# A decoder layer on eight cores: six constants set by another engine, and all loads and steps in a new order

## The chip, the cores and the metric

The kernel runs on the eight cores of one Trainium2 chip. Each core computes four of the 32 samples, and no core speaks to another. The metric is device time in microseconds (us) of the slowest core, as the median over runs.

A core has TensorE (PE: matmuls and transposes, into eight banks of PSUM), VectorE (DVE), ScalarE (ACT), GpSimd (POOL) and SyncE (SP), which issues all loads and stores. Each engine works through its own queue in order and waits on semaphores; an instruction that waits holds all behind it on its engine.

## The reference

One decoder layer over x (32 samples of 256 tokens by 256 features) and a context of 77 tokens, all in float32:

```python
x = x + self_attention(layernorm(x))            # 16 heads, rotary embedding
x = x + cross_attention(layernorm(x), context)  # 16 heads, 77 keys
x = x + ffn(layernorm(x))
# ffn: six nodes, 8 heads each
...
q = ew[c, 0] * (nodes[in_q] @ We[eq] + be[eq])
k = ew[c, 1] * (nodes[in_k] @ We[ek] + be[ek])
v = ew[c, 2] * (nodes[in_v] @ We[ev] + be[ev])
o = _mha(q, k, v, Wq[c], Wk[c], Wv[c], Wo[c])
nodes[c] = act_w[c] * o + q
...
# the last node goes through a layer norm with gain and shift
```

So a sample passes through eight stages of attention: self (stage 0), cross (1) and the six nodes (2 to 7).

## The kernel before

Samples go through in two pairs, 0 with 1, then 2 with 3. The work is cut into some 1,700 steps, and one string, ORDER, lists them all. Each engine runs through that list and issues the steps that are its own, so the string sets the order of each engine's queue. A step reads KIND, then sample, stage, group and half: `MX0.0.3.1` is the maximum of sample 0, stage 0, head group 3, second half. What follows an @ is the first PSUM bank of a step on TensorE: four banks for S and ST, one or two for the others. A step waits on semaphores for its inputs and for the readers of the banks it takes over.

The steps that the texts below name:

- Loads, on SyncE: LOADX (a sample), LOADC (a context), LW0 (self weights, their bias and two rotary tables), LW1 (the small scale and bias vectors ew_c, aw_c, be_c), LW2 (w_out and a bias row read into all 128 partitions), LW3 (cross weights with their bias row), LW4 and LW5 (the node weights, 1536 KB each), LW6 (three more such rows), LU (the units of weights that are to be multiplied with each other, 512 KB each).
- Set-up, once for all samples: PM and PK deal the tables back (TensorE, then ScalarE), WP deals weights back (VectorE), FU multiplies two weights (TensorE) and FE scales the product (VectorE), FB, BT, NB and RB carry biases through weights (TensorE) and BR, BE, NBE, RE keep them (VectorE), SR spreads a bias (VectorE), SC scales node weights on ScalarE: SC0 to SC2 wait for LW4, SC3 to SC5 for LW5, all of them for LW1. HE scales or copies a unit on GpSimd.
- A stage: LNS, LNP, LNN (layer norm, on VectorE, GpSimd, VectorE), TR and TRE (transpose and its copy on ScalarE), Q, QB, K, V (TensorE) and their copies QI, KI, QH, KH, VE (ScalarE). In self attention the rotary embedding comes between: QC, KC (GpSimd) and QS, KS (VectorE, a shuffle, a product and a sum). S is the scores (TensorE); MX takes row maxima on VectorE, of the first half from PSUM, of the second from the copy CP of ScalarE; NM splits the maxima (GpSimd), MT transposes them (TensorE), MR copies them (ScalarE). ST computes the scores once more, transposed, with the maxima taken off (TensorE), EX is the exponential (ScalarE), PV multiplies with the values and PS with ones (TensorE), RC and NR normalize (ScalarE, VectorE), OA and OB project (TensorE), XA, XB and NE add up.
- The end of a sample: FA, LNS, LNP, LNN, FX, STORE.

In the kernel before, six larger constants (v_half, neg_max and cross_k of both slots) are set by VectorE at the start, before it takes x_tok; TensorE waits for all constants of VectorE and for the identity matrix of GpSimd. The order list begins so:

```
LOADX0 LOADC1 LW0 LU4 LNS0.0 LW2 LNP0.0 LNN0.0 LW6 TR0.0@0 TRE0.0 LOADX1 LW3 PM0@2 WP0 Q0.0@0 PK0 SR0 LW1 QB0.0 K0.0@2
QI0.0 QC0.0 LOADC0 LW5 FU4@0 QS0.0 RB0@3 LU7 LNS1.0 KI0.0 LW4 V0.0@1 KC0.0 RE0 VE0.0 LNP1.0 KS0.0 XB0.0 WP1 KH0.0
```

## Time and profile before

| what | us |
|---|---|
| median of two runs | 655.48 (653.92 and 657.04) |
| the profiled execution, its own time | 658.15 |
| its slowest core, first to last instruction (core 2) | 656.4 |
| its fastest cores (0 and 3) | 646.1 |
| TensorE busy on core 2 | 599.6 (91% of the span) |
| VectorE, ScalarE, GpSimd busy on core 2 | 417.2, 377.0, 90.5 |
| loaded and stored by core 2 | 17.32 MB |

A busy share is a mean over stages with different limits, and matmuls are pipelined, so that a busy TensorE need not be at its peak. The granted clock is given as a share of 2.4 GHz: 0.50 over a window is 1.2 GHz throughout. An idle time is shown with what ended it.

### The profile page before, as it was taken

What the parts mean: (1) busy time and instruction counts of PE and PEld (TensorE: products, weight loads), DVE (VectorE), ACT (ScalarE), POOL (GpSimd) and SP (SyncE); (2) the same over time, 40 slices, a digit from 0 to 9 for tenths busy, and PEclk for the clock granted to TensorE, in tenths of its full rate; (3) what the DMA queues carried; (4) which work ended last, traced back from release to release, by engine and by line L of the source; (5) the groups of instructions that cost most, each with busy time, mean ns of one, the idle gap of its engine ahead of it and who ended that gap; (6) DMA issues with size and microseconds to landing.
All of it is one profiled execution on the core that took longest, in us unless ns stands there. A gap on an engine that the chain in (4) does not pass through costs nothing.

```text
span 656.4 us, 21200 instructions; the slowest of 8 cores (646.1 to 656.4 us)
## 1 busy us (share of the span) xinstructions
PE 599.6 (91%) x9230; PEld 355.5 (54%) x9230; DVE 417.2 (64%) x766; ACT 377.0 (57%) x651; POOL 90.5 (14%) x210
## 2 busy tenths in 40 slices
...
DMA packets 10028, 17.32 MB, mean 26 GB/s; under 512 B 2512, under 2 KB 5712, under 8 KB 9808
## 3 DMA queue, kind: packets, MB, share of 16 engines
...
q14 instruction: 18, 0.15, 0.1%
...
## 4 chain that ended last, share of the span: by engine, by line
PE 74%; DVE 11%; ACT 6%; issue 3%; SPq 3%; DMA 2%; POOL 1%; DVEq 0%; POOLq 0%; ACTq 0%
PE banks L1189 36%; PE banks L1195 35%; DVE row_max L1134 5%; ACT probs L924 4%; SPq L691 2%; DMA be_c<-in_be 2%; PE banks L1391 1%; PE banks L1334 1%; ACT late_scores L908 1%; ACT w_n L806 0%; DVE v_full L1108 0%; DVE context_t L1158 0%; DVE v_full L1111 0%; POOL inv_std L751 0%; DVE n_tok L1100 0%
## 5 line engine op out<-in xcount | busy, mean ns | idle before, releaser
L924 ACT ACTIVATE probs<-banks 128x1024 f32<-128x1024 f32 (+1 forms) x160 | 146.3, 936 | 68.5 <-PE banks L1189 65.3
L1134 DVE TENSOR_REDUCE row_max<-banks 128x4 f32<-128x1024 f32 (+1 forms) x80 | 90.1, 1136 | 67.8 <-PE banks L1189 66.8
L908 ACT ACTIVATE late_scores<-banks 128x1024 f32<-128x1024 f32 x64 | 65.3, 1024 | 52.9 <-PE banks L1189 42.7
L1189 PE MATMUL banks<-q_heads,k_heads 32*128 32x256 f32 (+1 forms) x1152 | 84.7, 403 | 10.6 <-ACT probs L924 5.7
L1189 PE MATMUL banks<-k_heads,q_heads 32*128 32x256 f32 (+1 forms) x1152 | 83.5, 409 | 8.2 <-DVE row_max L1134 3.5
L1134 DVE TENSOR_REDUCE row_max<-late_scores 128x4 f32<-128x1024 f32 x64 | 77.1, 1210 | 2.4 <-ACT late_scores L908 2.3
L781 POOL TENSOR_TENSOR neg_max<-row_max,zeros 128x8 fp32r<-128x8 f32 (+1 forms) x72 | 18.9, 263 | 418.7 <-DVE row_max L1134 418.6
L1189 PEld LDWEIGHTS banks<-q_heads,k_heads 32*128 32x128 f32 (+1 forms) x1152 | 51.9, 182 | 40.5 <-issue 18.0
L1189 PEld LDWEIGHTS banks<-k_heads,q_heads 32*128 32x128 f32 x1152 | 55.2, 195 | 34.1 <-issue 18.0
L1189 PE MATMUL banks<-probs,v_full 128*32 128x256 f32 x768 | 51.2, 383 | 2.1 <-issue 1.6
L1167 DVE TENSOR_TENSOR n_tok<-probs 128x512 f32<-128x512 f32 x48 | 34.2, 712 | 27.7 <-PE banks L1189 17.8
L1167 DVE TENSOR_TENSOR pair_sums<-probs 128x512 f32<-128x512 f32 x48 | 34.7, 723 | 21.0 <-ACT probs L924 19.0
L1195 PE MATMUL banks<-edge_t,w_n 128*32 128x256 f32 x768 | 47.5, 381 | 0.4 <-ACT edge_t L960 0.2
L1195 PE MATMUL banks<-node_t,w_n 128*32 128x256 f32 x768 | 46.5, 380 | 0.6 <-ACT late_scores L908 0.2
L1189 PE MATMUL banks<-max_rows,pick_max 8*128 8x512 f32 (+1 forms) x320 | 46.9, 562 | 0.0
L1195 PE MATMUL banks<-context_t,w_n 128*32 128x256 f32 x640 | 42.2, 380 | 0.0
L1195 PE MATMUL banks<-h_t,w_n 128*32 128x256 f32 x640 | 39.0, 388 | 0.0
L1195 PE MATMUL banks<-w_n,node_t 128*32 128x256 f32 x640 | 38.4, 380 | 0.2 <-ACT probs L924 0.2
L1189 PEld LDWEIGHTS banks<-probs,v_full 128*32 128x32 f32 x768 | 21.8, 109 | 24.9 <-issue 13.5
L1195 PEld LDWEIGHTS banks<-node_t,w_n 128*32 128x32 f32 x768 | 25.7, 110 | 17.3 <-issue 3.0
L1195 PEld LDWEIGHTS banks<-edge_t,w_n 128*32 128x32 f32 x768 | 24.8, 109 | 17.6 <-issue 4.1
L1155 DVE TENSOR_TENSOR probs<-banks,context_t 128x256 f32<-128x256 f32 x48 | 20.2, 422 | 19.6 <-ACT context_t L947 19.0
...
## 6 DMA issues: line engine op xcount, KB each, us to landing
...
```

The source lines that it names most:

```text
L691: sp.dma_start(dst, src).then_inc(sem[f"w_loaded{a[1]}"], 16)
L781: done(pool.tensor_tensor(high, negated, zero, ALU.add), "max_split", (a, "high"))
L908: done(act.activation(late_scores[s][:, :, :], psum[:, b0:b0 + 2, :], ACT.Copy), "scores_copied", a)
L924: done(act.activation(probs_of(b, j, g, p)[0:rows, :, 0:kt, :] .rearrange("p c k t -> p c (k t)"), psum[0:rows, b0:b0 + 2, 0:kt * T], ACT. ...
L1134: done(dve.reduce_max(maxima, scores, AX_X, negate=True), "max_taken", a)
L1155: done(dve.tensor_tensor(product, sums, inverse, ALU.mult), "newton_in", (a, "product"))
L1167: done(dve.tensor_tensor(added(s, p), both[:, :, 0, :], both[:, :, 1, :], ALU.add), "tiles_added", a)
L1189: return nc.tensor.matmul(bank_ap, lhs, rhs, start=start, stop=stop, **kw)
L1195: last = nc.tensor.matmul(out_ap[r:min(r + ROWS, rows), :], lhs[:, r:min(r + ROWS, rows)], rhs, start=start, stop=stop, skip_group_check=True)
L1334: last = nc.tensor.transpose(bank_of(a)[:, d * T + q * P:d * T + (q + 1) * P], n_tok[s][:, q, d * P:(d + 1) * P], ident[:, :])
L1391: last = nc.tensor.transpose(bank_of(a)[:, q * P:(q + 1) * P], neg_max[s][:, q, :].bitcast(F32), ident[:, :])
```

## The change

The six constants are set by GpSimd, after the identity matrix; GpSimd, ScalarE and TensorE wait for them by a count of GpSimd's own, and VectorE does not set them any more. ORDER is written anew, with the same steps: 37 on SyncE, 566 on TensorE, 445 on VectorE, 528 on ScalarE, 116 on GpSimd, before and now. No step does other work than before. The core of the diff (of the string, the first lines and the end):

```diff
-CONSTS = 5 + 3 * SLOTS + 10
+CONSTS = 5 + 10
+POOL_CONSTS = 2 + 3 * SLOTS
...
-LOADX0 LOADC1 LW0 LU4 LNS0.0 LW2 LNP0.0 LNN0.0 LW6 TR0.0@0 TRE0.0 LOADX1 LW3 PM0@2 WP0 Q0.0@0 PK0 SR0 LW1 QB0.0 K0.0@2
+LOADX0 LW0 LOADC0 LOADX1 LNS0.0 LU4 LW3 LNP0.0 LNN0.0 TR0.0@0 LW1 TRE0.0 PM0@2 SR0 WP0 LW2 V0.0@0 PK0 LNS1.0 LW6
+Q0.0@2 LNP1.0 VE0.0 QB0.0 LNN1.0 LU7 K0.0@0 LW4 QI0.0 QC0.0 LOADC1 TR1.0@2 LW5 FU4@3 QS0.0 TRE1.0 Q1.0@2 FE4 KI0.0
...
-PS2.7.1 RC2.7.1 FA3 OB2.7.0 NR2.7.1 LNS3.7 OB2.7.1 FA2 LNP3.7 LNN3.7 LNS2.7 FX3 LNP2.7 LNN2.7 STORE3 FX2 STORE2
+PA2.7.1.0 LNP3.7 RC2.7.0 PV2.7.1@3 PA2.7.1.1 NR2.7.0 PS2.7.1 RC2.7.1 LNN3.7 OB2.7.0 NR2.7.1 FX3 OB2.7.1 STORE3 FA2
+LNS2.7 LNN2.7 LNP2.7 FX2 STORE2
...
             pool.affine_select(out=ident[:, :], in_=ident[:, :], compare_op=ALU.not_equal, fill=1.0,
                                base=0, pattern=[[-1, P]], channel_multiplier=1).then_inc(consts_p, 1)
+            for s in range(SLOTS):
+                pool.memset(v_half[s][:, :, :, :], 1.0).then_inc(consts_p, 1)
+                pool.memset(neg_max[s][:, :, :].bitcast(F32), 0.0).then_inc(consts_p, 1)
+                pool.memset(cross_k[s][:, :, :], 0.0).then_inc(consts_p, 1)
+            pool.wait_ge(consts_p, POOL_CONSTS)
             pool.wait_ge(consts_v, CONSTS)
...
             act.preload_act_table_set("natural_log_exp_and_others")
+            act.wait_ge(consts_p, POOL_CONSTS)
             act.wait_ge(consts_v, CONSTS)
...
-            for s in range(SLOTS):
-                dve.memset(v_half[s][:, :, :, :], 1.0).then_inc(consts_v, 1)
-                dve.memset(neg_max[s][:, :, :].bitcast(F32), 0.0).then_inc(consts_v, 1)
-                dve.memset(cross_k[s][:, :, :], 0.0).then_inc(consts_v, 1)
...
-            pe.wait_ge(consts_p, 2)
+            pe.wait_ge(consts_p, POOL_CONSTS)
```

Three places in the queues. First TensorE, from the first projections of sample 0 to its first scores (h_t0 and h_t1 are the normed inputs of samples 0 and 1; w_qk with a count of 32 is Q, QB and K; node_t0 is FU4; w_out with spread_b is RB0; k_heads with q_heads is S; the trace counts two records for each of these matmuls). Before:

```order
L1195 MATMUL banks<-h_t0,w_qk 32x256 x32
L1189 MATMUL banks<-node_t0 128x256 x4
L1189 MATMUL banks<-w_out,spread_b 128x256 x2
L1195 MATMUL banks<-w_qkv,h_t0 32x256 x16
L1189 MATMUL banks<-b_x,back_16 128x4
L1189 MATMUL banks<-k_heads0,q_heads0 128x256 x16
L1195 MATMUL banks<-c_t0,w_xqk 32x77 x16
L1334 MATMUL banks<-ident,n_tok1 128x128 x4
L1189 MATMUL banks<-k_heads0,q_heads0 128x256 x8
L1195 MATMUL banks<-w_qkv,h_t1 32x256 x16
```

Now:

```order
L1196 MATMUL banks<-w_qkv,h_t0 32x256 x16
L1196 MATMUL banks<-h_t0,w_qk 32x256 x32
L1335 MATMUL banks<-ident,n_tok1 128x128 x4
L1190 MATMUL banks<-node_t0 128x256 x4
L1196 MATMUL banks<-h_t1,w_qk 32x256 x16
L1196 MATMUL banks<-w_qkv,h_t1 32x256 x16
L1196 MATMUL banks<-h_t1,w_qk 32x256 x16
L1190 MATMUL banks<-w_out,spread_b 128x256 x2
L1190 MATMUL banks<-k_heads0,q_heads0 128x256 x16
L1190 MATMUL banks<-b_x,back_16 128x4
```

V0.0 stands ahead of Q0.0, and the transposes, Q, V and K of sample 1 stand ahead of RB0 and the first scores; the cross keys (c_t0) went behind.

Second ScalarE, from the first key heads (KH0.0) to the second or third copy of scores (late_scores0 is CP, w_n with ew_c or aw_c and be_q is SC, b_xqk is PK1). Before:

```order
L866 ACTIVATE k_heads0<-v_full0,parity 128x2x256 x2
L818 ACTIVATE b_xqk<-banks 128x4
L908 ACTIVATE late_scores0<-banks 128x1024
L831 ACTIVATE cross_k0<-banks,b_xqk 128x77 x2
L812 ACTIVATE h_t1<-banks 128x512
L908 ACTIVATE late_scores0<-banks 128x1024
L895 ACTIVATE v_half1<-banks 128x16x16 x2
L802 ACTIVATE be_q<-be_c,ew_c 128x2
L806 ACTIVATE w_n<-w_n,ew_c 128x512
L806 ACTIVATE w_n<-w_n,aw_c 128x512
L908 ACTIVATE late_scores0<-banks 128x1024
```

Now:

```order
L867 ACTIVATE k_heads0<-v_full0,parity 128x2x256 x2
L845 ACTIVATE n_tok1<-banks,b_qk 128x256 x2
L909 ACTIVATE late_scores0<-banks 128x1024
L803 ACTIVATE be_q<-be_c,ew_c 128x2
L807 ACTIVATE w_n<-w_n,ew_c 128x512
L807 ACTIVATE w_n<-w_n,aw_c 128x512
L819 ACTIVATE b_xqk<-banks 128x4
L909 ACTIVATE late_scores0<-banks 128x1024
L807 ACTIVATE w_n<-w_n,aw_c 128x512
L909 ACTIVATE late_scores0<-banks 128x1024
```

SC2, which waits for LW4, stands behind the first copy of scores and ahead of PK1 and of the second copy; before, two copies stood ahead of the first SC (SC5, which waits for LW5), and PK1 ahead of both.

Third TensorE in the middle, where samples 2 and 3 (slots 0 and 1) are in self attention (w_qkv,h_t1 is V3.0, c_t0 is K2.1, neg_max0 is MT2.0, q_heads0 first is ST). Before:

```order
L1189 MATMUL banks<-k_heads0,q_heads0 128x256 x8
L1195 MATMUL banks<-h_t1,w_qk 32x256 x16
L1195 MATMUL banks<-w_qkv,h_t1 32x256 x16
L1189 MATMUL banks<-k_heads0,q_heads0 128x256 x8
L1195 MATMUL banks<-c_t0,w_xqk 32x77 x16
L1189 MATMUL banks<-k_heads1,q_heads1 128x256 x16
L1391 MATMUL banks<-ident,neg_max0 128x128 x2
L1189 MATMUL banks<-q_heads0,k_heads0 128x256 x8
L1189 MATMUL banks<-max_rows0,pick_max 128x512 x4
```

Now:

```order
L1190 MATMUL banks<-k_heads0,q_heads0 128x256 x8
L1196 MATMUL banks<-c_t0,w_xqk 32x77 x16
L1196 MATMUL banks<-w_qkv,h_t1 32x256 x16
L1190 MATMUL banks<-k_heads1,q_heads1 128x256 x8
L1392 MATMUL banks<-ident,neg_max0 128x128 x2
L1190 MATMUL banks<-q_heads0,k_heads0 128x256 x8
L1190 MATMUL banks<-max_rows0,pick_max 128x512 x4
L1190 MATMUL banks<-k_heads1,q_heads1 128x256 x16
```

V3.0 stands behind K2.1, and MT2.0 stands behind the first scores of sample 3 where it stood behind the first two.

In the loads, LW3 and LW1 go ahead of LW2 and LW6, LOADX1 ahead of LU4, and LW4 ahead of LW5. At the end of VectorE's queue, LNN3.7 and FX3 stand ahead of the last sample's FA2.

## Rows read from the trace of the kernel before

**Rows 1.** Spans and granted clock of two of the eight cores.

```profile
core 0: 646.1 us, clock 0.982
core 2: 656.4 us, clock 0.971
```

**Rows 2.** Core 2: window, length, busy PE, PEld, DVE, ACT, POOL; clock, DMA, GB/s.

```profile
0.00:33.00 33.00, 16.97 (x138) 9.60 (x142) 16.90 (x51) 6.54 (x14) 6.79 (x13) 0.92 0.74 165
33.00:60.00 27.00, 24.15 (x302) 15.15 (x294) 17.98 (x32) 20.24 (x35) 6.36 (x13) 0.90 0.53 182
120.00:340.00 220.00, 215.96 (x3554) 127.84 (x3554) 139.35 (x228) 133.39 (x229) 25.91 (x65) 1.00 0.01 4
340.00:435.00 95.00, 78.17 (x1120) 43.68 (x1116) 63.73 (x133) 56.97 (x100) 19.80 (x42) 0.89 0.03 7
```

**Rows 3.** TensorE on core 2, first 48 us: start, duration, line, operation, idle before.

```profile
11.55 2.06 PE L1189 MATMUL banks<-dealt_tables,back 128*128 128x512 f32 x2
13.54 5.67 PE L1195 MATMUL banks<-h_t,w_qk 128*32 128x256 f32 x64
19.14 1.99 PE L1189 MATMUL banks<-node_t 128*128 128x256 f32 x8
28.54 0.56 PE L1189 MATMUL banks<-b_x,back 128*128 128x4 f32 x2 [4.69 <-DMA row_out<-in_xbo]
32.45 2.09 PE L1189 MATMUL banks<-k_heads,q_heads 32*128 32x256 f32 x16 [1.33 <-DVE w_n L996]
40.33 1.15 PE L1189 MATMUL banks<-k_heads,q_heads 32*128 32x256 f32 x16
41.40 3.66 PE L1195 MATMUL banks<-h_t,w_qk 128*32 128x256 f32 x64
47.78 0.41 PE L1391 MATMUL banks<-ident,neg_max 128*128 128x128 f32 x2
```

**Rows 4.** A window of 20 us on core 2, with the granted clock (columns of rows 2).

```profile
20.00:40.00 20.00, 13.98 (x157) 9.13 (x158) 12.44 (x20) 5.81 (x12) 5.60 (x7) 0.74 0.86 245
```

**Rows 5.** VectorE and ScalarE on core 2 in the first 48 us.

```profile
23.75 0.72 DVE L1108 STREAM_SHUFFLE v_full<-n_tok 128x512 f32<-128x512 f32 x1
25.23 1.64 DVE L1118 TENSOR_TENSOR v_full<-v_full,pair_sums 128x512 f32<-128x512 f32 x1
26.90 1.33 ACT L866 ACTIVATE k_heads<-v_full,parity 128x512 f32<-128x512 f32 x2 [2.32 <-DVE v_full L1118]
31.65 0.75 DVE L996 TENSOR_SCALAR w_n<-banks,ew_c 128x512 f32<-128x512 f32 x1 [2.14 <-DMA be_c<-in_be]
```

**Rows 6.** Windows with DMA rates (last column, GB/s): two of core 2, one of core 0.

```profile
0.00:34.00 34.00, 17.97 (x150) 10.31 (x150) 17.90 (x51) 6.54 (x14) 7.67 (x14) 0.91 0.75 168
34.00:36.00 2.00, 2.00 (x42) 1.32 (x35) 1.56 (x3) 1.23 (x2) 0.39 (x1) 0.50 0.91 301
0.00:28.00 28.00, 16.59 (x148) 10.10 (x150) 17.84 (x51) 6.42 (x14) 7.95 (x14) 0.97 0.80 231
```

**Rows 7.** The first transpose of the maxima on core 0.

```profile
40.63 0.41 PE L1391 MATMUL banks<-ident,neg_max 128*128 128x128 f32 x2
```

**Rows 8.** Constants on GpSimd and VectorE, core 2.

```profile
0.72 0.20 POOL L1464 MEMSET ident<- 128x128 f32 x1 [0.29 <-POOLq L1585]
1.10 0.70 DVE L1487 MEMSET v_half<- 128x768 f32 x1
```

**Rows 9.** The middle: TensorE and VectorE of core 2, then TensorE of core 0.

```profile
363.30 3.80 PE L1189 MATMUL banks<-k_heads,q_heads 32*128 32x256 f32 x32 [2.82 <-ACT k_heads L866]
365.45 1.23 DVE L1134 TENSOR_REDUCE row_max<-banks 128x4 f32<-128x1024 f32 x1 [1.46 <-PE banks L1189]
357.56 3.47 PE L1189 MATMUL banks<-k_heads,q_heads 32*128 32x256 f32 x32 [2.84 <-ACT k_heads L866]
```

**Rows 10.** VectorE at the end, core 2.

```profile
649.74 0.87 DVE L1089 SCALAR_TENSOR_TENSOR node_t<-node_t,moments,gain 128x256 f32<-128x256 f32 x2
651.60 0.85 DVE L1184 SCALAR_TENSOR_TENSOR x_tok<-node_t,inv_std,x_tok 128x256 f32<-128x256 f32 x2
```

More of the change, by code:

```diff
@@ L237 @@
 ORDER = """
-LOADX0 LOADC1 LW0 LU4 LNS0.0 LW2 LNP0.0 LNN0.0 LW6 TR0.0@0 TRE0.0 LOADX1 LW3 PM0@2 WP0 Q0.0@0 PK0 SR0 LW1 QB0.0 K0.0@2
-QI0.0 QC0.0 LOADC0 LW5 FU4@0 QS0.0 RB0@3 LU7 LNS1.0 KI0.0 LW4 V0.0@1 KC0.0 RE0 VE0.0 LNP1.0 KS0.0 XB0.0 WP1 KH0.0
-PM1@1 LOADX2 S0.0.3@4 PK1 FE4 LNN1.0 S0.0.0@0 MX0.0.3.0 XB1.0 CP0.0.0 MX0.0.0.0 K0.1@4 KI0.1 TR1.0@5 MX0.0.0.1
-S0.0.1@0 TRE1.0 V1.0@5 MX0.0.1.0 NM0.0.0 CP0.0.1 MX0.0.1.1 S0.0.2@0 VE1.0 SR1 SC5 NM0.0.1 Q1.0@5 MX0.0.2.0 CP0.0.2
-QB1.0 QI1.0 K1.0@4 MX0.0.2.1 LU8 CP0.0.3 NM0.0.2 FB0@5 QC1.0 SC4 MX0.0.3.1 FU7@6 QS1.0 SC3 NM0.0.3 MT0.0@7 MR0.0
@@ L358 @@
-PS2.7.1 RC2.7.1 FA3 OB2.7.0 NR2.7.1 LNS3.7 OB2.7.1 FA2 LNP3.7 LNN3.7 LNS2.7 FX3 LNP2.7 LNN2.7 STORE3 FX2 STORE2
+LOADX0 LW0 LOADC0 LOADX1 LNS0.0 LU4 LW3 LNP0.0 LNN0.0 TR0.0@0 LW1 TRE0.0 PM0@2 SR0 WP0 LW2 V0.0@0 PK0 LNS1.0 LW6
+Q0.0@2 LNP1.0 VE0.0 QB0.0 LNN1.0 LU7 K0.0@0 LW4 QI0.0 QC0.0 LOADC1 TR1.0@2 LW5 FU4@3 QS0.0 TRE1.0 Q1.0@2 FE4 KI0.0
+QB1.0 WP1 KC0.0 V1.0@0 QI1.0 KS0.0 QC1.0 K1.0@2 LU8 VE1.0 QS1.0 KH0.0 RB0@0 S0.0.1@4 RE0 KI1.0 SR1 XB0.0 S0.0.0@0
+MX0.0.1.0 KC1.0 LOADX2 CP0.0.0 MX0.0.0.0 PM1@4 XB1.0 SC2 MX0.0.0.1 S0.0.2@0 PK1 FB0@5 KS1.0 NM0.0.0 CP0.0.1 RB1@4 SC0
```

230 lines of the change are left out of this document (115 added, 115 removed).

## The prediction

> **What bounds the kernel now.** I read the page's busy shares first, then the cores [rows 1], the busy time by stage, and the timeline of each engine where a stage has idle time. TensorE is busy for 599.6 of 656.4 us on core 2, so what can be won is its idle time and the time that it spends at half clock. By stage [rows 2]: the first 33 us hold 16.0 us without TensorE; 33 to 60 hold 2.9, the 220 us from 120 to 340 only 4.0; 340 to 435, where samples 2 and 3 start, hold 16.8. The clock is below full in the first two stages (0.92, 0.90) and in the middle (0.89). A new order can win in the start, the middle and the last few us; in the rest there is little to win and something to lose.
>
> The start: TensorE stops ahead of 28.54 for 4.69 us, for a bias row that comes late [rows 3]; in the 20 us around that stop the granted clock is 0.74 on the mean [rows 4]. Between the levels 0.50 and 1.00 this is 10.4 us at 1.2 GHz. VectorE has the key heads of sample 0 ready for ScalarE at 26.9, but then waits until 31.65 for be_c to scale FE4 [rows 5], and the second half of the first scores, S0.0.1, starts behind it at 32.45 [rows 3]. So at the start the loads set the time: in 34 us core 2 gets 168 GB/s, in the next two 301; core 0 gets 231 over its first 28 us [rows 6]. This difference stays to the end: core 0 comes to its first transposed maxima (MT0.0) at 40.63 and core 2 at 47.78, and they end at 646.1 and 656.4 [rows 1, 3, 7]. MT0.0 is my mark for the start.
>
> **The change part by part, on core 2.**
>
> *Constants.* One memset of v_half takes VectorE 0.70 us [rows 8]; the other two of a slot have fewer elements (0.2 to 0.3 each by proportion), so some 2.3 us leave VectorE. GpSimd takes 0.20 for 128 elements [rows 8]; its price for 768 is not shown: at VectorE's speed 2.3 us in all, in proportion to its own row 2.3 / 0.70 x 768 / 128 x 0.20 = 3.9 us. It follows the identity matrix and ends by about 5 us. TensorE's first work waits for the self weights until 11.55 [rows 3], and the layer norm of sample 0 is done well ahead of that: 0 us, with about 3 us of cover; each us that GpSimd needs beyond that would cost one.
>
> *First projections.* LOADC goes behind the weights, which come perhaps 0.5 us earlier. PM0 (2.06) then Q0, QB0 and K0: 5.67 us partly at half clock, 3.66 at full [rows 3]; V0 with half as many matmuls 1.8. From 10.9 TensorE gets to 13.0 with PM0, to 20.5 with V0, Q0 and K0, to 23.0 with the transposes of sample 1 and FU4 (1.99 [rows 3]), and to 28.5 with Q1, K1 and V1 (3.66 + 1.83). These now fill the 4.69 us stop. RB0 makes it 29.5.
>
> *LW1 ahead.* All loads up to LW1 are 3.39 MB by their shapes: at 168 GB/s 20.2 us, at a rate of 132 (below the mean, as loads ramp up) 25.7; I take 22. Then FE4 (0.75), WP1 (1.07 in proportion, one large copy) and KS0 need no wait for be_c. KS0 takes from 23.75 to 26.87 in the trace, 3.1 us with its last sum at 1.64 beside an operation of GpSimd, or 2.2 if that took 0.72 as the shuffle does [rows 5]; KH0 1.33. S0.0.1 begins at 29.5 to 32. The Trainium skill, SBUF — State Buffer, section "SBUF: two separate sides", has a VectorE operation with two SBUF inputs and a GpSimd operation that reads SBUF lock each other out; the 1.64 agrees with it, and by it every product that the new order sets beside GpSimd's would lose some 0.9 us.
>
> *To MT0.0.* VectorE has eight maxima (1.23 each [rows 9], 9.8 us, less one that starts under the scores), the keys of sample 1 (2.2), a few copies and a split of maxima (1.7): MT0.0 at about 43.6 if nothing else waits. But ScalarE now meets SC2 behind its first copy of scores, and SC2 waits for LW4. Everything issued up to LW4 is 6.28 MB: 5.71 MB are in at 34 us (34 times 168), the rest at 301 by 35.9 [rows 6]. ScalarE reaches SC2 near 33, so it stands some 3 us; behind it wait PK1, whose bank RB1 takes over, and the second copy of scores, which VectorE's maxima need. I take MT0.0 at 46.5, bounds 43.6 (no wait) and 48.5 (wait and nothing overlapped). It was 47.78, and ahead of it TensorE now does RB1, FU8 and the first scores of sample 1 as well, which stood behind: 1.0 (half of FU4) + 1.99 + 1.15 [rows 3] = 4.1. The gain is 47.8 + 4.1 - 46.5 = 5.4; I take **5**, bounds 3.3 and 8.3. On core 0, where LW4 is in by 27.4 (6.28 MB at 231) and nothing stands at SC2, MT0.0 at 42.6 against 40.6 + 4.1 gives only about 2: what was late there was less.
>
> *The middle.* TensorE waits 2.82 us for the key heads of sample 2 ahead of S3.0, on core 0 2.84 as well, and VectorE 1.46 for the scores that follow [rows 9]. The new order puts V3 (1.83) behind K2.1 and into that gap, and MT2.0 ahead of the second scores of sample 3. But the keys themselves are made by VectorE and ScalarE, full there, no sooner: filled by 1.83, the wait largely comes back as another one. I take **-2**, bounds 0 and -4.5.
>
> *The end.* LNN3.7 and FX3 (0.87 + 0.85 [rows 10]) leave the chain that ends last, behind the last projection: -1.7, less up to 0.7 for the last sum's place behind them: **-1**.
>
> *All the rest* (some 500 us, 4.0 us of idle time in the longest stage): 0, bounds ±3. Steps that now fill gaps early are missing later, and pieces of work are the same in number and kind.
>
> Sum: -5 - 2 - 1 = -8: 656.4 becomes 648.4, and the profiled execution's own 658.15 becomes 650.1. The median of the runs, 655.48, is 2.7 below that execution, whose slowest core got its loads late; there a start as on core 0 wins less, so I take 7 off: **648.5 us**, own range 645 to 653.
>
> **The rivals.**
>
> *The clock drops again.* Half clock came with the stop of 4.69 us [rows 3, 4]. Now nothing is waited for there, but the wait at SC2 leaves TensorE without work near 33 to 37, a new stop of nearly that size, since Q, K and V of sample 1, which stood there at 41.40 [rows 3], are already done. A second stretch of 8 us at 1.2 GHz, an estimate from the 10.4, with half of it bound by TensorE costs 4: 652.5. For it: VectorE, and not TensorE, sets the pace there. Against: small pieces (RB1, FU8, S1) lie in it. Chance 0.20. By the Trainium skill, TensorE: Matmul & The Clock Gate, section "What's actually happening", the half rate is the default and activity releases it; the 0.74 after the stop agrees, and by that rule this rival is the one to fear.
>
> *Slower: LW4 lands late.* Before, only SC5 and its fellows stood behind the node weights, with two copies of scores ahead; now SC2 holds up ScalarE's second copy. At 132 GB/s, LW4 lands at 47.6; VectorE's remaining maxima (6 x 1.23), a copy and the wait of TensorE move MT0.0 to about 58, past 51.9 (47.8 + 4.1), and half the clock is lost for some us more. From LW4 at about 41 on nothing is won. With -3 from middle and end: 656.4 + 6 + 2 - 3 = 661. Against: no core of this trace was that slow (the slowest had 6.28 MB by 35.9). Chance 0.12.
>
> *More is won.* LW4 is there in time, as on core 0, TensorE keeps its clock, and the late cores catch up in the middle, where the clock of 0.89 [rows 2] has 20 us at half level in 95, some 4 to 5 us to give back: -8.3 - 4.5 - 1.7, 640.5 against the median. For it: fewer idle stretches. Against: the gap on keys is on both cores alike. Chance 0.16.
>
> **How the numbers follow.** The forecast has 0.52, the half clock 0.20, the late load 0.12, the larger gain 0.16. The range leaves about half of the larger gain and half of the late load out, 0.14 in all: 639 to 659. 2% (13.1 us, about what a measurement of this kernel can tell from no change) bounds "faster" at 642.4 and "slower" at 668.6: faster 0.15 (nearly all of the larger gain), same 0.82, slower 0.03 (the tail of the late load).
>
> **What the changed profile would show.** Start right: no wait of VectorE for be_c, TensorE busy from 13 to 29, clock above 0.9 from 20 to 40, MT0.0 at about 46.5 on the late cores and 42.6 on the early, SC2 ended by LW4 after about 3 us. Middle right: V3 inside the wait for the keys of sample 2, and another wait of over 1 us near it. End right: LNN3.7 and FX3 before the last FA2. Constants right: TensorE's first matmul not ended by GpSimd. The forecast is wrong if LW4 lands behind 41, if the steady stages lose more than 3 us to steps moved out of them, or if GpSimd's constants take over 8 us.

## The result, and the profile after

| | before | changed |
|---|---|---|
| median of the runs, us | 657.34 (18 runs) | 664.66 (19 runs) |
| lowest and highest, us | 653.27, 669.43 | 660.24, 681.57 |
| the profiled execution, its own time, us | 658.15 | 663.08 |
| the slowest core in it, us | 656.4 | 661.3 |

The ratio is 1.0095, 95% interval 1.0068 to 1.0122: the change makes the kernel slower by about 1%, within the 2% that bounds "same". The forecast was 648.5 us, range 639 to 659: wrong in size and in sign. (Disturbed runs are left out of every ratio, not of the medians; in one set of four kernels, with e9, e12, e13 and e14, the kernel before was disturbed on that chip, so these four have a trace and no ratio.)

Lines after are those of before plus one. The cores of the changed kernel, span and granted clock, against [rows 1]:

```profile
core 0: 661.3 us, clock 0.972
core 1: 649.9 us, clock 0.979
core 2: 657.9 us, clock 0.972
```

Core 0 was among the fastest and is now the slowest. Its stages, with the columns of [rows 2]:

```profile
0.00:33.00 33.00, 21.23 (x248) 12.11 (x248) 19.89 (x51) 9.08 (x20) 10.25 (x20) 1.00 0.75 163
33.00:60.00 27.00, 21.07 (x199) 14.64 (x195) 18.65 (x31) 16.53 (x28) 5.47 (x15) 0.87 0.65 223
...
340.00:435.00 95.00, 75.59 (x1100) 42.44 (x1096) 65.10 (x134) 56.02 (x97) 20.84 (x42) 0.88 0.03 10
```

TensorE is busy for 4.3 us more in the first 33 us than it was on core 2, for 3.1 less in the next 27, and for 2.6 less in the middle (340 to 435), at a clock that is no better there (0.88 and 0.89). Core 0 itself was busy for 21.59, 24.14 and 78.25 us in these stages before, so it is busy for less in all three. To see where the time went on all cores, I took the start of each sample's transposes of its normed input (TR, with sample and stage) as marks, and the median of each mark over the eight cores of each profiled execution; a stretch is the difference of two such medians:

| stretch | before, us | changed, us | difference |
|---|---|---|---|
| to TR1.2 | 147.4 | 147.3 | -0.1 |
| TR1.2 to TR2.0, steady stages | 176.1 | 177.3 | +1.2 |
| TR2.0 to TR3.0 | 22.0 | 22.7 | +0.7 |
| TR3.0 to TR2.1, samples 2 and 3 start | 43.7 | 47.6 | +3.9 |
| TR2.1 to TR3.2 | 50.1 | 54.3 | +4.2 |
| TR3.2 to the end | 209.4 | 208.1 | -1.3 |

Differences of medians need not fit any one core. By the means over the eight cores they are +0.4, +1.1, +1.2, +2.1, +3.3 and -1.4, 6.6 us in all; the ratio of the runs makes 6.2 us of the 655.48. By either count nothing was won by TR1.2, some 2 us are lost in the steady stages, and most of the loss lies between 345 and 450 us. I go through it in that order.

**The start.** On core 0, TensorE from 20 us to MT0.0 (as [rows 3]; the last row is MT0.0), and ScalarE:

```profile
27.86 0.92 PE L1190 MATMUL banks<-w_out,spread_b 128*128 128x256 f32 x3
...
30.73 0.38 PE L1190 MATMUL banks<-w_out,spread_b 128*128 128x256 f32 x1 [1.96 <-issue]
...
41.40 2.07 PE L1190 MATMUL banks<-w_x,spread_b 128*128 128x256 f32 x4 [4.36 <-ACT b_xqk L819]
43.27 3.62 PE L1190 MATMUL banks<-node_t 128*128 128x256 f32 x8
...
51.77 0.44 PE L1392 MATMUL banks<-ident,neg_max 128*128 128x128 f32 x2
```

```profile
39.77 0.29 ACT L803 ACTIVATE be_q<-be_c,ew_c 128x2 f32<-128x2 f32 x1 [5.64 <-DMA w_n<-in_wo_p]
```

Work runs on to 28.8 without the stop of 4.69 [rows 3], as forecast. But two new waits come. First, w_out with spread_b (RB0) is cut after three of its four matmuls: 1.96 us of "issue", which is time in which the engine waited for nothing that the profile shows. Second, SC2 on ScalarE stands 5.64 us for LW4 (w_n from in_wo_p), and RB1 on TensorE behind it 4.36 us for the bank that PK1 (b_xqk) has to empty. Behind that stop node_t takes 3.62 us where it took 1.99 [rows 3]: half clock. MT0.0 is at 51.77 here; on core 1, with no stop and with LW4 in time, at 40.69. SC2 waits on cores 0, 5 and 7 alone (5.64, 4.20 and 1.32 us).

The cut is at the 443rd instruction of TensorE in the trace (matmuls, weight loads and waits counted), and it is there on cores 0, 2, 4 and 6 (6.32 us on core 2) and on none of the odd ones. The DMA queues of cores 2 and 1 between 16 and 26 us (queue, kind, packets, MB, share of 16 engines) show the difference:

```profile
q1 hardware_dynamic: 1037, 1.06, 71.4%
```

```profile
q1 hardware_dynamic: 1934, 2.90, 97.1%
q8 instruction: 1, 0.02, 0.6%
```

On core 1 a packet of instructions came in this time; on core 2, and on 0, 4 and 6, none did, and TensorE went on only when one had come at 27 to 30 us. In the kernel before, TensorE reaches its 443rd instruction at 31 to 39 us and never waits for it. By the Trainium skill, Runtime: NRT & Kernel Launch, section "Instruction fetch mechanics", an engine's instructions come in blocks of 16 KiB through a DMA queue of its own, and the cost of crossing a block's boundary is "mostly hidden". The packets agree (0.02 MB each); the 6.32 us, beside the loads of these first 30 us, does not.

**What the start won was work done ahead.** TensorE of core 1, before and then after (window, length, busy PE with count, and so on):

```profile
0.00:85.00 85.00, 67.37 (x731) 41.80 (x732) 57.14 (x119) 41.24 (x72) 16.87 (x38) 0.96 0.53 148
85.00:155.00 70.00, 66.60 (x1006) 39.04 (x1009) 42.67 (x108) 38.74 (x76) 22.17 (x29) 1.00 0.11 33
```

```profile
0.00:85.00 85.00, 73.05 (x870) 47.89 (x870) 62.04 (x128) 43.41 (x76) 22.21 (x49) 1.00 0.51 154
85.00:155.00 70.00, 62.48 (x926) 34.94 (x926) 39.43 (x96) 38.93 (x76) 20.98 (x24) 0.95 0.08 26
```

5.7 us more TensorE work is done by 85 us, and 4.1 us less in the next 70. Over the eight cores the medians are 67.8 and 70.9 us, then 67.0 and 63.0: +3.1 and -4.0. The pieces that filled the start had filled the gaps of the stages behind it. By this reading TR1.2 comes no sooner, with or without the two waits of the start; e2, e8, e18 and e19 below put it to the test.

**The middle.** TensorE of core 0 where samples 2 and 3 start, against [rows 9], then VectorE:

```profile
362.23 1.91 PE L1196 MATMUL banks<-w_qkv,h_t 128*32 128x256 f32 x32
367.28 1.31 PE L1190 MATMUL banks<-k_heads,q_heads 32*128 32x256 f32 x16 [3.15 <-ACT k_heads L867]
368.52 0.69 PE L1392 MATMUL banks<-ident,neg_max 128*128 128x128 f32 x2
369.68 2.09 PE L1190 MATMUL banks<-q_heads,k_heads 32*128 32x256 f32 x16 [0.47 <-ACT max_rows L912]
...
371.98 1.92 PE L1190 MATMUL banks<-k_heads,q_heads 32*128 32x256 f32 x16
375.25 2.09 PE L1190 MATMUL banks<-k_heads,q_heads 32*128 32x256 f32 x16 [1.35 <-DVE row_max L1135]
...
383.98 0.44 PE L1392 MATMUL banks<-ident,neg_max 128*128 128x128 f32 x2
```

```profile
370.57 1.22 DVE L1135 TENSOR_REDUCE row_max<-late_scores 128x4 f32<-128x1024 f32 x1 [0.72 <-ACT late_scores L909]
373.97 1.23 DVE L1135 TENSOR_REDUCE row_max<-banks 128x4 f32<-128x1024 f32 x1 [2.17 <-PE banks L1190]
...
377.41 1.22 DVE L1135 TENSOR_REDUCE row_max<-banks 128x4 f32<-128x1024 f32 x1 [1.09 <-PE banks L1190]
```

V3 (362.23) stands ahead of the wait as forecast, and the wait for the key heads is 3.15 where it was 2.84. Behind it the scores of sample 3 come one group at a time: the second group (371.98) is put behind ST2.0.0 and takes the first group's banks, VectorE gets nothing for 0.72, 2.17 and 1.09 us, and TensorE waits for the maxima in turn (1.35). The granted clock falls with it. Three windows of core 0 after, one of the start and two of the middle, then the two of the middle before, at the same steps (the columns of [rows 2]):

```profile
20.00:40.00 20.00, 13.67 (x178) 8.54 (x170) 15.24 (x23) 6.14 (x14) 8.07 (x8) 1.00 0.86 221
360.00:380.00 20.00, 14.91 (x200) 9.92 (x190) 15.65 (x22) 10.51 (x17) 3.98 (x12) 0.74 0.01 2
420.00:440.00 20.00, 15.77 (x174) 7.46 (x178) 9.83 (x27) 8.72 (x19) 3.17 (x7) 0.66 0.01 2
```

```profile
355.00:375.00 20.00, 14.96 (x228) 10.55 (x231) 16.25 (x25) 13.91 (x21) 4.54 (x13) 0.91 0.05 15
410.00:430.00 20.00, 16.79 (x218) 8.03 (x222) 11.29 (x33) 10.62 (x24) 3.05 (x7) 0.83 0.01 2
```

From 20 to 40 us, where the clock was 0.74 on core 2 [rows 4], it is 1.00 on core 0 and 0.83 on core 2. In the middle core 0 has 0.74 where it had 0.91, and 0.66 where it had 0.83; core 2 had 0.74 and 0.76 there already before. Over the eight cores the mean granted clock from 340 to 395 us is 0.955 before and 0.91 now, and from 395 to 450 us 0.91 and 0.85. At full speed that is some 5.5 us of TensorE's time, an estimate of the most that these drops can have cost. The second place is the cross attention of sample 3, where TensorE waits 3.11 us for the split maxima and then works at half clock (1.94 for the same 16 matmuls that took 1.05 ahead of the wait); core 0, and then the same wait before, 0.58 us:

```profile
422.24 1.05 PE L1196 MATMUL banks<-w_x,context_t 128*32 128x256 f32 x16
...
427.69 0.66 PE L1392 MATMUL banks<-ident,neg_max 128*128 128x128 f32 x2 [3.11 <-POOL neg_max L785]
428.27 1.94 PE L1196 MATMUL banks<-w_x,context_t 128*32 128x256 f32 x16
```

```profile
412.88 0.41 PE L1391 MATMUL banks<-ident,neg_max 128*128 128x128 f32 x2 [0.58 <-POOL neg_max L784]
```

**Constants and the end.** GpSimd's memsets on core 0, and VectorE's last steps (as [rows 8] and [rows 10]):

```profile
1.41 0.74 POOL L1470 MEMSET v_half<- 128x768 f32 x1
...
3.44 0.23 POOL L1472 MEMSET cross_k<- 128x156 f32 x1
```

```profile
651.58 0.87 DVE L1090 SCALAR_TENSOR_TENSOR node_t<-node_t,moments,gain 128x256 f32<-128x256 f32 x2
...
653.50 0.87 DVE L1185 SCALAR_TENSOR_TENSOR x_tok<-node_t,inv_std,x_tok 128x256 f32<-128x256 f32 x2
654.77 0.69 DVE L1178 TENSOR_TENSOR node_t<-banks,row_last 128x512 f32<-128x512 f32 x1 [0.40 <-PE banks L1196]
```

The constants are done at 3.67 us, and no work waits for them. LNN3.7 and FX3 stand ahead of the last FA2, as forecast.

### The profile page after: what moved, and what is told of

Same layout as the page of the kernel before. It is cut to its first block, busy times and chain, and to the rows that moved or that the text cites. A ratio compares the mean times of both kernels' runs of the same rounds, so it can differ in the third digit from the quotient of the medians.

```text
span 661.3 us, 21205 instructions; the slowest of 8 cores (649.9 to 661.3 us)
## 1 busy us (share of the span) xinstructions
PE 599.3 (91%) x9230; PEld 355.5 (54%) x9230; DVE 417.7 (63%) x760; ACT 375.7 (57%) x651; POOL 94.8 (14%) x216
## 3 DMA queue, kind: packets, MB, share of 16 engines
HBM read 14.90 MB, written 1.05 MB: 24 GB/s over the span
## 4 chain that ended last, share of the span: by engine, by line
PE 75%; DVE 8%; ACT 7%; issue 3%; SPq 3%; DMA 2%; POOL 1%; POOLq 0%; DVEq 0%; ACTq 0%
PE banks L1190 38%; PE banks L1196 35%; ACT probs L925 4%; DVE row_max L1135 3%; SPq L692 3%; DMA w_n<-in_wo_p 2%; PE banks L1392 1%; PE banks L1335 1%; SPq L706 1%; ACT late_scores L909 1%; DVE v_full L1156 0%; DVE v_full L1145 0%; DVE v_full L1142 0%; DVE context_t L1159 0%; DVE n_tok L1101 0%
## 5 line engine op out<-in xcount | busy, mean ns | idle before, releaser
L925 ACT ACTIVATE probs<-banks 128x1024 f32<-128x1024 f32 (+1 forms) x160 | 145.3, 936 | 70.9 <-PE banks L1190 69.3
L1190 PE MATMUL banks<-q_heads,k_heads 32*128 32x256 f32 (+1 forms) x1152 | 86.3, 410 | 7.3 <-ACT probs L925 3.8
L909 ACT ACTIVATE late_scores<-banks 128x1024 f32<-128x1024 f32 x64 | 65.4, 1024 | 46.5 <-PE banks L1190 42.8
L1190 PE MATMUL banks<-k_heads,q_heads 32*128 32x256 f32 (+1 forms) x1152 | 81.5, 400 | 7.6 <-DVE row_max L1135 3.8
L1190 PEld LDWEIGHTS banks<-k_heads,q_heads 32*128 32x128 f32 x1152 | 53.5, 190 | 36.7 <-issue 18.5
L1190 PEld LDWEIGHTS banks<-q_heads,k_heads 32*128 32x128 f32 (+1 forms) x1152 | 52.5, 185 | 36.7 <-issue 19.0
L1168 DVE TENSOR_TENSOR pair_sums<-probs 128x512 f32<-128x512 f32 x48 | 33.0, 688 | 23.9 <-ACT probs L925 23.9
L1196 PE MATMUL banks<-context_t,w_n 128*32 128x256 f32 x640 | 42.2, 380 | 0.0
```

Source lines behind the costliest of these rows:

```text
L909: done(act.activation(late_scores[s][:, :, :], psum[:, b0:b0 + 2, :], ACT.Copy), "scores_copied", a)
L925: done(act.activation(probs_of(b, j, g, p)[0:rows, :, 0:kt, :] .rearrange("p c k t -> p c (k t)"), psum[0:rows, b0:b0 + 2, 0:kt * T], ACT. ...
L1168: done(dve.tensor_tensor(added(s, p), both[:, :, 0, :], both[:, :, 1, :], ALU.add), "tiles_added", a)
L1190: return nc.tensor.matmul(bank_ap, lhs, rhs, start=start, stop=stop, **kw)
L1196: last = nc.tensor.matmul(out_ap[r:min(r + ROWS, rows), :], lhs[:, r:min(r + ROWS, rows)], rhs, start=start, stop=stop, skip_group_check=True)
```

## The experiments

Five explanations of the 1% stand against each other: the constants; the loads of the start (SC2 and the cut RB0); the seam at which work done ahead is missing; the new order of the steady stages; and the new order where samples 2 and 3 start. Cutting the order list at a step, with the new order ahead of it and the old one behind, tells how far the loss reaches; small edits then undo one place. "Median core" is the median span of the eight cores, meaned over the runs of a ratio.

**e1: the old order, constants on GpSimd.**

```diff
-                dve.memset(v_half[s][:, :, :, :], 1.0).then_inc(consts_v, 1)
+                pool.memset(v_half[s][:, :, :, :], 1.0).then_inc(consts_p, 1)
...
```

> The kernel before with the six constants on GpSimd and the old order: the first part of the change alone. Theory A (the loss comes from the order, step by step: 4.6 us won by 85 us, then some 4 lost from 105 to 160, some 8 lost where samples 2 and 3 start, 1 lost at the end): the constants are hidden, ratio to the kernel before 1.000, between 0.997 and 1.003. Rival B (the loss is made by the loads and by GpSimd at the start, on the core that gets its data last, and all that follows only carries it on): if GpSimd's part counts, up to 1.005.

Measured: 1.0023 [0.9997, 1.0048]. The constants cost or give nothing that can be told from 0.

**e2, e3, e4: the new order up to three places (about 88, 165 and 310 us), then the old one.** At each seam steps that were already done are left out behind it, and banks are changed where needed.

```diff
-ST1.0.1@4 FE14 LU0 S0.1.0@0 EX1.0.1.0 MX0.1.0.0
+ST1.0.1@4 FE14 S0.1.0@0 MX0.1.0.1 MX0.1.0.0 NM0.1.0
...
-NM1.2.0 Q0.3@3 CP1.2.1 MX1.2.1.0 QB0.3 MX1.2.1.1
+NM1.2.0 Q0.3@1 CP1.2.1 MX1.2.1.0 V0.3@0 MX1.2.1.1 QB0.3
...
-QB1.7 RC0.7.1 LNN2.0 OB0.7.0 QH1.7.0 NR0.7.1
+QB1.7 RC0.7.1 LNN2.0 NR0.7.1 OB0.7.0 QH1.7.0
```

> The new order up to ST1.0.1 (some 88 us), from there all steps that are left in the old order. Theory A: the start is won, less what fillers used early are missing later: 0.993 to 1.000, and the half clock at 105 to 115 us comes only if the missing fillers make it. Rival B: the whole loss is there already, 1.0095 as with the whole change (1.006 to 1.012).

> The new order up to OA0.3 (some 165 us), from there the old one with its PSUM banks swapped by halves. Theory A: start won and given back from 105 to 160: 0.9985, between 0.995 and 1.003; the middle and the end are as before. Rival B: 1.0095.

> The new order up to QB1.7 (some 310 us), from there the old one, so that samples 2 and 3 start and end as in the kernel before. Theory A: the loss of 8 in the middle and of 1 at the end is gone: 0.9985, between 0.995 and 1.003, and half clock between 340 and 440 falls from some 27 us a core to the 10 to 24 of before. Rival B: 1.0095, as the middle only carries on what the start lost.

Measured: e2 1.0114 [1.0076, 1.0152], e3 1.001 [0.9977, 1.0042], e4 1.0044 [1.0017, 1.0071]. The kernel before has a median core of 650.1 and a slowest of 654.2 on this chip; e2 657.2 and 661.4, e3 649.5 and 654.8, e4 649.4 and 656.9. So:

- The new start with the old order right behind it (e2) loses all that the change loses, in another place: TR1.2 comes at 154.2 us where it came at 147.4. Between 85 and 125 us TensorE is busy for 30.9 to 33.2 us on the eight cores, where it was busy for 36.7 to 38.2. This is the seam: the old order counts on work that the new start has already done. The banks that were changed there are a second possible cause, which e2 alone does not exclude.
- The new order up to 165 us neither wins nor loses (e3). Up to 310 us it costs nothing on the median core and 2.7 us on the slowest. The metric is the slowest core, so by the metric e4 has 0.0044 of the 0.0095 already, with an interval above 1.
- What the change loses on the median core (656.3 in its own runs, against 649.4 in e4) is lost mostly behind 310 us, as far as two sets of runs compare; in the marks TR1.2 to TR2.0 has +1.2 in both.

In SC2's wait the start has a cost that depends on the core. ScalarE of core 6 in e3, where LW4 is late, with the columns of [rows 5]:

```profile
36.57 0.30 ACT L803 ACTIVATE be_q<-be_c,ew_c 128x2 f32<-128x2 f32 x1 [5.50 <-DMA w_n<-in_wo_p]
```

**e5, e6, e7: the change with the old order put back at two places in the middle.** e5 puts back the start of sample 3's scores (KS3.0 to MT3.0), e6 its cross attention (TRE3.1 to ST3.1.0), e7 both.

```diff
-KH3.0 FA1 NM2.0.3 S3.0.0@0 LNS1.7 MT2.0@4 MR2.0 MX3.0.0.0 LNP1.7 CP3.0.0 ST2.0.0@4 MX3.0.0.1 S3.0.1@0
+KH3.0 S3.0.0@4 MX3.0.0.0 NM2.0.3 S3.0.1@0 CP3.0.0 MT2.0@6 MX3.0.0.1 MR2.0 ST2.0.0@4
...
-QH3.1.0 S3.1.0@0 EX2.1.3.0 PV2.1.2@4 MX3.1.0.1
+QH3.1.0 EX2.1.2.1 S3.1.2@0 EX2.1.2.0 S3.1.0@4 MX3.1.2.1
```

> The whole change, but from KS3.0 to MT3.0 the steps stand as before: the first two score steps of sample 3 go out together, on banks of their own, ahead of MT2.0, where the change put the second one behind ST2.0.0 and on the banks of the first. Theory A (the middle loses by these two places, each a wait that brings half clock after it): VectorE's idle times of 2.17 and 1.09 us ahead of the maxima of sample 3 go, the cross transposes of sample 2 come 3 to 5 us sooner, ratio to the kernel before 1.0035, between 1.001 and 1.006. Rival C (steps that fill gaps are missing everywhere behind the start, so a wait that goes comes back at the next place): 1.0095, no sooner at the transposes of sample 3 for the nodes.

> The whole change, but from TRE3.1 to ST3.1.0 the steps stand as before: the two cross score steps of sample 3 go out together on two sets of banks, where the change has the second on the banks of the first, behind its maxima. Theory A: the idle time of 3.1 us ahead of MT3.1 goes, and half clock after it falls from 13.7 to 7 us or less (3.4 us): 1.0035, between 1.001 and 1.006. Rival C: 1.0095.

> The whole change with both of these places as before, all else new, the end too. Theory A: 7 us less than the change, about where the kernel with the old middle and end is: 1.002, between 0.999 and 1.005; the cross and node transposes of samples 2 and 3 within 1.5 us of those of the kernel before. Rival C: 1.0095, and the idle time stands in other places.

Measured: e5 1.0021 [1.0002, 1.0040], e6 1.0081 [1.0050, 1.0113], e7 1.0019 [0.9999, 1.0039], against 1.0095 for the change. TensorE and VectorE of core 0 in e5:

```profile
362.14 3.08 PE L1190 MATMUL banks<-k_heads,q_heads 32*128 32x256 f32 x32 [3.15 <-ACT k_heads L867]
...
376.24 0.41 PE L1392 MATMUL banks<-ident,neg_max 128*128 128x128 f32 x2
```

```profile
363.56 1.23 DVE L1135 TENSOR_REDUCE row_max<-banks 128x4 f32<-128x1024 f32 x1 [1.26 <-PE banks L1190]
...
368.67 1.22 DVE L1135 TENSOR_REDUCE row_max<-banks 128x4 f32<-128x1024 f32 x1 [0.24 <-PE banks L1190]
```

The wait for the keys is 3.15 as in the change, so it isn't the cause. From S3.0.0 to MT3.0 it takes 14.1 us where the change takes 16.7, and VectorE's waits of 2.17 and 1.09 us are gone. Over the eight cores the change takes 14.5 to 18.0 us here, 16.1 on the mean, and e5 14.1 to 15.6, 14.6 on the mean; the mean clock from 340 to 395 us is back at 0.95. The ratios differ by 4.9 us, but come from two sets of runs. The traces show 2.6 us at this place on core 0 and 1.5 on the mean of the cores, and 2.2 in the medians (TR3.0 to TR2.1 takes 45.4 where the change takes 47.6); the rest isn't located. The edit also moves FA1 and LNS1.7 on VectorE, so it shows the place; that it is the banks rests on the waits.

The cross attention is not mended in the same way. In e7, TensorE of core 0, against the 3.11 us shown above:

```profile
418.75 0.41 PE L1392 MATMUL banks<-ident,neg_max 128*128 128x128 f32 x2 [0.61 <-POOL neg_max L785]
...
423.75 1.94 PE L1196 MATMUL banks<-w_x,context_t 128*32 128x256 f32 x16 [3.08 <-DVE context_t L1159]
```

The wait for the maxima shrinks to 0.61 us, and one of 3.08 us for the normalized context of sample 2 comes five us later. TR2.1 to TR3.2 takes 55.0 us in e7, 53.3 in e5 and 54.3 in the change, against 50.1 before: the wait was moved, not removed.

**e8, e13, e18: e3 with the loads of the start moved.** e8 puts LU7 behind LW4 and LW6 (three rows read into all partitions) behind LW5; e13 moves LU7 alone, e18 LW6 alone.

```diff
-LNS1.0 LW6 Q0.0@2 LNP1.0 VE0.0 QB0.0 LNN1.0 LU7 K0.0@0 LW4 QI0.0 QC0.0 LOADC1 TR1.0@2 LW5 FU4@3
+LNS1.0 Q0.0@2 LNP1.0 VE0.0 QB0.0 LNN1.0 K0.0@0 LW4 LU7 QI0.0 QC0.0 LOADC1 TR1.0@2 LW5 LW6 FU4@3
```

> The kernel with the new first 165 us and the old rest (ratio 1.001), with one more edit: LU7 (512 KB) behind LW4 and LW6 (384 KB) behind LW5. Theory A: LW4 lands some 3.6 us sooner (0.9 MB at 250 GB/s), SC2 waits 1.5 us or less on every core where it waited up to 5.5, MT0.0 comes 2 us sooner on the late cores; whether this reaches the end is open: 0.996 to 1.001. If the rows of LW6, small pieces, are what held up the fetch of TensorE's instructions, the stop of 2 to 6 us at its 443rd instruction goes too; if it is the mass of data in flight, the stop stays on about half of the cores. Rival C: no gain at the transposes of samples 0 and 1 for the nodes, 1.001.

> The new first 165 us and the old rest (1.001), with LU7 alone behind LW4, LW6 at its place ahead of it. If the rows of LW6 (three loads of 128 KB that read one row into all partitions) are what holds up the fetch of TensorE's instructions: the stop of 2 to 6 us at the 443rd instruction is there on some cores, as without the edit. If the mass of data in flight is: with 512 KB less ahead, the stop is gone or under 1 us. LW4 lands 2 us sooner than without the edit, 1.5 later than with both; ratio 0.998, between 0.995 and 1.001.

> The new first 165 us and the old rest (1.001) with LW6 alone behind LW5, LU7 at its place. Theory A: SC2 waits up to 4 us instead of 5.5, as LW4 comes 1.5 us sooner, and FU7 does not wait: 0.998, between 0.995 and 1.001, behind the kernel with both loads late (0.9956) by the half of its gain. If the rows of LW6 are what holds up the fetch of instructions, no stop of over 1 us at the 443rd instruction on any core; if it is the mass, on two or three.

Measured: e8 0.9956 [0.9927, 0.9984], e18 1.0006 [0.9987, 1.0026]; e13 has a trace alone. e8 is the only one of the fourteen versions with a ratio whose interval lies wholly below 1: against before, its slowest core is 2.9 us and its median core 2.6 us faster. It can't be set beside e3 us for us: in the traces of e5 to e8 every core has a granted clock of 0.81 from 23 to 29 us, in those of e3 and e18 1.00. ScalarE of core 6 in e8, and the cores' MT0.0 at 42.2 to 44.1 us, show the start as it was meant:

```profile
31.74 0.29 ACT L803 ACTIVATE be_q<-be_c,ew_c 128x2 f32<-128x2 f32 x1
```

SC2 waits on no core of e8, and no core stops at the 443rd instruction. In e13 two cores stop there (8.0 and 3.9 us), and SC2 waits up to 5.45; in e18 none stops. Over all kernels with the new start, 16 of the 64 cores with LW6 at its new place stop for over 1 us, and 3 of 48 with LW6 behind LW5. The first packet of instructions (queue q8) comes at 25.6 us or later on each of these 19 cores, and at 25.5 or sooner on each of the other 93, so that what TensorE stops for is this packet. That the rows of LW6 hold it up is likely from the counts, and not shown packet by packet.

**e9 and e15: e5 with e8's loads, the same kernel twice, as e9 has no ratio.**

> The whole change with two edits: LU7 behind LW4 and LW6 behind LW5, and the steps from KS3.0 to MT3.0 as before. Theory A (the loss is made of these two places, each with what it sets off): 1.0095 less 0.0054 (the loads, measured on the other base) less 0.0074 (the scores of sample 3): 0.997, between 0.994 and 1.000. Rival C (steps that fill gaps are missing, so gains do not add): 1.002 or more, no better than with the scores alone.

> The whole change with two edits, as the run that gave no comparison: LU7 behind LW4 and LW6 behind LW5, and the steps from KS3.0 to MT3.0 as before. Theory A: the scores give 0.0074 back; of the 0.0054 of the loads less, since LU7 came too late for FU7 on three of eight cores in the trace (5.0 us of wait there): 1.000, between 0.997 and 1.003. Rival C (gains do not add): 1.0035 or more.

Measured: e15 1.0028 [1.0001, 1.0055]. The two mended places don't add up to e8's gain: from TR2.1 to TR3.2, e15 takes 53.6 us, and from TR1.2 to TR3.0 200.3, where e8 with the old order takes 50.6 and 198.4. By these marks the start's gain is lost to what is left of the new order behind 165 us; by its ratio e15 can't be told from e5. And on late cores a load is merely waited for elsewhere; TensorE of core 2 in e9, at FU7:

```profile
43.29 3.75 PE L1190 MATMUL banks<-node_t 128*128 128x256 f32 x8 [5.01 <-DMA node_t<-in_units]
```

**e16: e3 with LW6 late, and SC2, SC0 and SC4 behind the last copy of scores.**

```diff
-XB1.0 SC2 MX0.0.0.1
+XB1.0 MX0.0.0.1
...
-NM0.0.2 CP0.0.3 RE1
+NM0.0.2 CP0.0.3 SC2 SC0 SC4 RE1
```

> The new first 165 us and the old rest, LW6 behind LW5, LU7 at its place, and SC2, SC0 and SC4 behind the last copy of scores of sample 0, where LW4 has landed on every core. Theory A (the slowest core is made by waits for loads at SC2, FU7 and the fetch): no wait for LW4 or LU7 of over 0.5 us, MT0.0 of the late cores at 44 or sooner, ratio 0.994, between 0.991 and 0.997, the best of all. Rival C: SC2's three operations (1.7 us) behind the copies delay the first exponentials, 0.998 or more.

Measured: 1.0034 [1.0011, 1.0057], no gain. ScalarE doesn't wait for LW4 among the scores, but TensorE then waits 1.2 to 5.5 us at FU8 and FU7 on five cores, and 1.6 to 2.1 for the cross keys on the other three. The loads are the limit, whichever step meets them first.

**e14: e8 with the new order again from about 500 us (OB2.3.1).** It asks whether the new order's end (-1.3 in the medians) is worth keeping.

> The kernel with LW4 sooner (new first 165 us, old middle: 0.9956), and from OB2.3.1 (some 490 us) the new order again, with LNN3.7 and FX3 ahead of the last sample's end. Theory A: the steady stages cost nothing, the end gains 1 us: 0.994, between 0.991 and 0.997, faster than the kernel before and than the whole change. Rival C: the new end costs 1 us or more, 0.997 or above.

It has no ratio, and one trace doesn't tell one us of the whole: left open.

**e12 and e17 (the same kernel), e19, e20: the old order with late rows.** e17 is e1 with LW6 behind LW4; e19 the kernel before with that edit alone; e20 moves LOADC1 there too.

```diff
-LNP0.0 LNN0.0 LW6 TR0.0@0
+LNP0.0 LNN0.0 TR0.0@0
...
-KI0.0 LW4 V0.0@1
+KI0.0 LW4 LOADC1 LW6 V0.0@1
```

> The old order with the constants on GpSimd (1.0023) and one more edit: LW6 (384 KB, not needed before 100 us) behind LW4. Theory A (the start follows the loads on its path): cross weights and the small vectors land some 2 us sooner, the stop of TensorE for the bias row of 2.7 to 4.7 us gets shorter by as much, and MT0.0 comes 1 to 2 us sooner on the late cores: 0.999, between 0.996 and 1.002. Rival D (only the new step order can use sooner loads): 1.0023, MT0.0 where it was.

> The old order with the constants on GpSimd (1.0023) and LW6 behind LW4, as the run that gave no comparison. Theory A (the old start waits for loads too): the stop of TensorE for the bias row of 2.7 to 4.7 us gets some 2 us shorter, 0.999, between 0.996 and 1.002. Rival D: 1.0023, nothing moves.

> The kernel before with one step moved: LW6 behind LW4, constants on VectorE as before. If the constants are hidden on either engine (theory A): 0.9978 as with them on GpSimd, between 0.995 and 1.000. If GpSimd's part costs the 0.0023 that the first run showed: 0.9955.

> The same with LOADC1 (77 KB), which stands second in the old order, behind LW4 too. Theory A: the self weights land some 0.4 us sooner and with them the whole start: 0.0005 below the run with LW6 alone, 0.994 to 0.999, faster than both kernels. Rival: TensorE's first work waits for the layer norm or for the tables as before, no change against LW6 alone.

Measured: e17 0.9978 [0.9954, 1.0002], e19 1.0013 [0.9981, 1.0044], e20 0.9974 [0.9936, 1.0011]. TensorE of core 2 in e17, against the 4.69 us of [rows 3]:

```profile
27.45 2.95 PE L1190 MATMUL banks<-k_heads,q_heads 32*128 32x256 f32 x32 [2.01 <-ACT k_heads L867]
...
42.61 0.41 PE L1392 MATMUL banks<-ident,neg_max 128*128 128x128 f32 x2
```

The stop that I took for the main thing to win is gone, a wait of 2.01 us for the key heads comes in its place, and MT0.0 is at 42.61 on the core that had it at 47.78 [rows 3]; over the eight cores it is at 39.7 to 42.6, where it was at 40.3 to 47.8. The kernel gains 0.2%, at most 0.5% by the interval, not told apart from none. This prices the start without the rest of the new order.

The marks set the two starts side by side. With the old steps and LW6 late, TR1.2 comes at 145.1 us in e19 and at 143.6 in e20; with the new steps it comes at 146.0 in e18 and at 145.0 in e8. So once loads are moved, the new steps of the start show no gain at this mark over the old ones. The comparison isn't clean: in e18 TensorE still waits up to 3.5 us for LU7, and e8 has the low clock of its set in the start. A gain of some 2 us isn't excluded; one of 5 would be seen.

## Why the prediction was wrong

**The step that failed first: work done ahead was counted as a gain.** The prediction added 1.0 + 1.99 + 1.15 = 4.1 us of work that now stands ahead of MT0.0 to the old 47.8, and took the difference to the new MT0.0 as won. Its rest term then held "steps that now fill gaps early are missing later" at 0. The work that moved ahead is seen (5.7 us on core 1 by 85 us), and so is what it costs (4.1 by 155). At TR1.2 the change stands at -0.1, not -5, and the late loads alone did not take the 5: e8, where no core stops or waits at SC2, has TR1.2 at 145.0, no sooner than the old steps with LW6 late (145.1 in e19, 143.6 in e20). e2 shows the price at a seam, and e17 that removing the stop itself is worth at most 0.5% by its interval.

**The load that was in time came late.** The sum took core 0 as the core on which LW4 is early (in by 27.4) and nothing stands at SC2, with MT0.0 at 42.6. There it waited 5.64 us, and MT0.0 came at 51.8. On core 2, for which the sum had some 3 us at SC2, SC2 did not wait; its MT0.0 at 49.0, against 46.5 forecast, comes with the stop of 6.32 us. That SC2 can wait was read rightly; what failed is that the loads' rates of the cores in one execution were taken for the next. Which core gets its loads late differs between the two (MT0.0 of before by core, 0 to 7: 40.6 44.2 47.8 40.3 41.3 42.4 43.2 45.4; after: 51.8 40.7 49.0 43.7 46.8 45.3 47.0 44.3). On core 0 this is the rival "LW4 lands late", which put its turning point at 41 us; here 39.8 went with an MT0.0 as late, with the stop at the 443rd instruction on top. That stop was in no case of the prediction; it needs TensorE to be ahead of its instructions, which the trace of before can't show.

**The middle, -2, measured +3.9 and +4.2 in the medians, +2.1 and +3.3 in the means.** The prediction saw that the wait for the keys comes back, and it does (3.15). It read the move of MT2.0 and ST2.0.0 ahead of the second scores as a filling of that gap. In the same stretch of the order stood its cost: S3.0.1 behind ST2.0.0, on the banks of S3.0.0, so that VectorE, which sets the pace, gets its scores late. The bound of 0 from above had no reason behind it. e5 shows that this place costs: putting it back leaves 1.0021 of 1.0095, though its trace shows only 1.5 to 2.6 us of these 4.9 at the place itself. Of the 4.2 us from TR2.1 to TR3.2 only the place is known: the waits at sample 3's cross attention and the half clock behind them. e6 and e7 moved the wait and won nothing there, so the cause there stays open.

**The rest, 0 with bounds ±3, measured +1.9** from TR1.2 to TR3.0 (+2.3 in the means), inside its bounds and not explained. e4 has the new order there up to 310 us and takes 177.3 us from TR1.2 to TR2.0, as the change does, against 176.1 before and 176.3 in e3.

**The end, -1, and the constants, 0.** From the last matmul to the end it takes 7.3 us before and 6.7 now (medians of the cores): -0.6, the forecast's direction and about half its size. The -1.3 from TR3.2 also holds some 200 us of steady stages. The constants are hidden, as forecast. e1 and e17 against e19 have no effect of the constants in a constant direction.

**The rivals.** "The clock drops again" had the right mechanism and the wrong place: behind the stop at SC2 the clock of core 0 from 33 to 60 us is 0.87 (1.00 before), but the larger drop is in the middle (0.74 and 0.66). By the Trainium skill, TensorE: Matmul & The Clock Gate, section "What's actually happening", the half rate is the default, which activity lifts; the rows agree on core 0, as the low windows at all three places hold a wait of TensorE (4.36, 3.15, 3.11 us). Before, the wait for the keys was nearly as long (2.84) and the window around it had 0.91, so the wait alone doesn't set the drop. "More is won" had the middle's clock rise; it fell. The range failed because every case took the middle as a gain and the rest as nothing, "LW4 lands late" too, with its -3 from middle and end. The pieces of the two profiled executions (-0.1 + 1.9 + 3.9 + 4.2 - 1.3 = +8.6 in the medians, 6.6 in the means) put 655.48 at 662 to 664, and the ratio puts it at 661.7; all are above the 659.
